# Products of a recurrent loop as four column tiles of 32 outputs

**Profiler page.** The page is one execution under the profiler, slowest core; times in us unless marked ns, Lnnn a source line. Parts: engine busy times, 40 slices in busy tenths (PEclk is TensorE's granted clock), DMA queues, the critical chain, the costliest instruction groups (busy, mean ns, idle before and its releaser), DMA issues.

```text
span 554.8 us, 12875 instructions
## 1 busy us (share of the span) xinstructions
PE 538.5 (97%) x4236; PEld 485.8 (88%) x4246; DVE 272.2 (49%) x1468; ACT 238.2 (43%) x1124; POOL 51.3 (9%) x67
## 2 busy tenths in 40 slices
PE   9999999999999999999999999999999999998991
PEld 6777899999999999999999999999999998656991
DVE  2333355445544554455445544554455456857451
ACT  2333344444444444444444444444444445442550
POOL 3000000000000000000000000000000007002786
PEclk9999999999999999999999999999999999989997
DMA  8950000000000000000000000000000000001443
GB/s 317 339 194 1 0 2 2 2 1 0 0 0 0 0 0 0 0 0 0 0 0 0 0 0 0 0 0 0 0 0 0 0 0 2 1 25 45 74 38 33
DMA packets 9783, 14.93 MB, mean 27 GB/s; under 512 B 2304, under 2 KB 8576, under 8 KB 9120
## 3 DMA queue, kind: packets, MB, share of 16 engines
q1 hardware_dynamic: 7296, 12.80, 6.6%
q0 software_dynamic: 2464, 1.84, 3.0%
HBM read 11.75 MB, written 2.89 MB: 26 GB/s over the span
## 4 chain that ended last, share of the span: by engine, by line
PE 92%; POOL 3%; DVE 2%; issue 1%; ACT 1%; DMA 1%; POOLq 0%; DVEq 0%
PE bank L335 91%; POOL out L329 2%; PE bank L338 1%; DMA xs<-xc_rows,source 1%; DVE conv L964 1%; POOLq L60 0%; ACT xc L750 0%; POOL xs L321 0%; DVE A L864 0%; DVE conv L961 0%; DVE Yg L1011 0%; DVE U L1001 0%; DVE S L1005 0%; DVE Bg L998 0%; ACT Bt L736 0%
## 5 line engine op out<-in xcount | busy, mean ns | idle before, releaser
L335 PE MATMUL bank<-warm 128*128 128x480 bf16 (+1 forms) x558 | 197.8, 370 | 1.6 <-POOL warm L295 1.3
L704 ACT ACTIVATE tr<-bank 128x4 f32<-128x4 f32 x256 | 44.3, 173 | 187.8 <-PE bank L335 187.8
L335 PE MATMUL bank<-w,hT 128*128 128x128 f32 x528 | 113.8, 309 | 0.0
L335 PE MATMUL bank<-yT,w 128*128 128x128 f32 x512 | 113.6, 312 | 0.0
L335 PEld LDWEIGHTS bank<-Q,gws 128*128 128x128 f32 x512 | 95.1, 190 | 10.8 <-DVE Q L893 3.6
L335 PEld LDWEIGHTS bank<-RH,gws 128*128 128x128 f32 x512 | 76.3, 188 | 23.0 <-DVE RH L891 5.3
L674 ACT ACTIVATE hT<-bank,b 128x128 f32<-128x128 f32 x260 | 91.5, 364 | 10.6 <-PE bank L335 10.6
L891 DVE SCALAR_TENSOR_TENSOR RH<-tr,G 128x4 f32<-128x4 f32 x256 | 42.4, 165 | 105.6 <-ACT tr L704 105.5
L335 PE MATMUL bank<-P,gws 128*128 128x4 f32 x512 | 93.8, 254 | 0.0
L335 PE MATMUL bank<-RH,gws 128*128 128x4 f32 x512 | 87.6, 241 | 0.0
L335 PEld LDWEIGHTS bank<-warm 128*128 128x128 bf16 x568 | 79.7, 144 | 6.3 <-issue 3.0
(11 more groups left out here) (179 smaller groups left out, 422.7 us busy)
## 6 DMA issues: line engine op xcount, KB each, us to landing
v<-in_v SPq DMA_DIRECT2D x3, 1536.0 KB, 12.5
w<-in_w SPq DMA_DIRECT2D x2, 2048.0 KB, 11.7
out<-ys SPq DMA_DIRECT2D x1, 896.0 KB, 16.1
xc_rows<-xct SPq DMA_DIRECT2D x1, 516.0 KB, 4.4
out<-acc SPq DMA_DIRECT2D x2, 256.0 KB, 2.5
gw<-in_gw SPq DMA_DIRECT2D x1, 448.0 KB, 3.0
small<-in_small SPq DMA_DIRECT2D x1, 448.0 KB, 6.0
b<-in_b SPq DMA_DIRECT2D x1, 256.0 KB, 14.1
```

The costliest lines, as they stand in the source:

```text
L335: return nc.tensor.matmul(o, lhsT, rhs, start=start, stop=stop, skip_group_check=True)
L704: nc.scalar.activation(tr[:, :], pre[0][:, :, t], ACT.Tanh, scale=0.5).then_inc(r_act, 1)
```

**Old kernel.**

| what | value |
|---|---|
| time, median of three runs | 555.63 us |
| span of the profiled execution | 554.8 us |
| TensorE matmul busy | 538.5 us (97%), 4236 instructions |
| TensorE weight load busy | 485.8 us (88%), 4246 instructions |
| VectorE busy | 272.2 us (49%) |
| ScalarE busy | 238.2 us (43%) |
| TensorE's share of the chain that ended last | 92% |
| mean granted clock, as a share of full speed | 0.990 |
| DMA read and written | 11.75 MB and 2.89 MB |

**Task.**

```python
def step(H, xs):
    xz, xr, xh = xs                       # products of x, known ahead of the loop
    Z = sigmoid(xz + H @ Whz.T + bhz)
    R = sigmoid(xr + H @ Whr.T + bhr)
    H_tilda = tanh(xh + R * H @ Whh.T + bhh)
    H_new = Z * H + (1.0 - Z) * H_tilda
    Y = H_new @ Whq.T + bhq
    return (H_new, Y)
...
h = gelu(expert_in @ W1 + b1)             # first mixture: 8 experts, 128 -> 512 -> 128
y = h @ W2 + b2
```

**Change tried.**

`mm_cols` issues a product as four, each with 32 columns of the stationary operand and 32 output partitions; all products of the loop but the injections of the input products go through it, the fillers too. In block 0 one input product takes the place of the second filler in steps 1 to 21, into two alternating buffers, and ScalarE evacuates one per step. Q's product for the next step is issued ahead of the step's last filler.

```diff
--- before.py
+++ after.py
@@ -52,6 +52,8 @@
 SORTED = TILES + E1 - 2
 CONV = ((0, 64), (64, 128), (128, 192), (192, 224), (224, 256))
 HEAD = 192
+COLS = 32
+XPRODS = 3 * (BLOCKS - 1)
 GRP = 512
 MPG = GRP // P
 
@@ -208,6 +210,7 @@
         ps_h = [bank[3 + k][:, :].rearrange("p (c t) -> p c t", c=HC) for k in range(2)]
         ps_y = bank[5][:, 0:D]
         ps_y2 = (ps_y, bank[2][:, 0:D])
+        ps_x = (bank[5][:, 0:P], bank[6][:, 0:P])
         ps_misc = bank[6]
         ps_warm = bank[7][:, :]
 
@@ -337,19 +340,22 @@
             def transpose(o, x, start=True):
                 return nc.tensor.matmul(o, x, ident, start=start, stop=True, is_transpose=True, skip_group_check=True)
 
+            def mm_cols(o, lhsT, rhs, start=False, stop=False):
+
+                for j in range(0, P, COLS):
+                    last = mm(o[j:j + COLS], lhsT[:, j:j + COLS], rhs, start=start, stop=stop)
+                return last
+
             def keep_warm(n):
 
-                mm(ps_warm[:, 0:n], warm[:, 0:P], warm[:, 0:n], start=True, stop=True)
-
-            def x_products(i):
-
-                pe.wait_ge(in_x, 16)
-                if i >= 2:
-                    pe.wait_ge(xp_done, i - 1)
-                for g in range(3):
-                    last = mm(ps_misc[:, g * P:(g + 1) * P], gw[:, g, :], x_sb[:, i * P:(i + 1) * P],
-                              start=(g == 0), stop=True)
-                last.then_inc(xp_ps, 1)
+                mm_cols(ps_warm[:, 0:n], warm[:, 0:P], warm[:, 0:n], start=True, stop=True)
+
+            def x_product(q):
+
+                k, g = 1 + q // 3, q % 3
+                if q >= 2:
+                    pe.wait_ge(xp_done, q - 1)
+                mm_cols(ps_x[q % 2], gw[:, g, :], x_sb[:, k * P:(k + 1) * P], start=True, stop=True).then_inc(xp_ps, 1)
 
             def inject(g, i):
 
@@ -362,19 +368,19 @@
 
             def y_product(i):
                 pe.wait_ge(g_rdy, i * STEPS + 1)
-                mm(ps_misc[:, 0:P], wq_g, G[:, :, :].rearrange("p b t -> p (b t)"), start=True, stop=True)\
+                mm_cols(ps_misc[:, 0:P], wq_g, G[:, :, :].rearrange("p b t -> p (b t)"), start=True, stop=True)\
                     .then_inc(yt_ps, 1)
 
             def router_product(s):
                 pe.wait_ge(yt_done, s)
-                mm(ps_misc[:, 0:E0], yT[:, :], wg[:, :], start=True, stop=True).then_inc(lg_ps, 1)
+                mm_cols(ps_misc[:, 0:E0], yT[:, :], wg[:, :], start=True, stop=True).then_inc(lg_ps, 1)
 
             def up(s, e, c):
                 if c == 0:
                     pe.wait_ge(gelu_done, gelu_cnt(s, e - 2))
                     if e == 0:
                         pe.wait_ge(yt_done, s)
-                m = mm(ps_h[e % 2][:, c, :], w1[:, e, c * P:(c + 1) * P], yT[:, :], start=(c == 0), stop=True)
+                m = mm_cols(ps_h[e % 2][:, c, :], w1[:, e, c * P:(c + 1) * P], yT[:, :], start=(c == 0), stop=True)
                 if c == HC - 1:
                     m.then_inc(up_ps, 1)
 
@@ -382,7 +388,7 @@
                 if c == 0:
                     pe.wait_ge(gelu_done, gelu_cnt(s, e))
                     pe.wait_ge(acc_done, down_cnt(s, e - behind))
-                m = mm(o, hT[e % 2][:, c, :], w2[:, e, c, :], start=(c == 0), stop=(c == HC - 1))
+                m = mm_cols(o, hT[e % 2][:, c, :], w2[:, e, c, :], start=(c == 0), stop=(c == HC - 1))
                 if c == HC - 1:
                     m.then_inc(down_ps, 1)
 
@@ -398,17 +404,22 @@
 
             def first_side(i, t, half):
 
-                keep_warm(WARM_FIRST)
-                if half == 1 and t % 4 == 1 and t // 4 + 1 < BLOCKS:
-                    x_products(t // 4 + 1)
+                if half == 1 and 1 <= t <= XPRODS:
+                    if t == 1:
+                        pe.wait_ge(in_x, 16)
+                    x_product(t - 1)
+                else:
+                    keep_warm(WARM_FIRST)
+
+            def q_product(n, t):
+                pe.wait_ge(q_rdy, n + 1)
+                mm_cols(pre[0][:, :, t], wr_q, Q4[:, :])
 
             def gru_block(i, side):
                 for t in range(STEPS):
                     n = i * STEPS + t
-                    pe.wait_ge(q_rdy, n + 1)
-                    mm(pre[0][:, :, t], wr_q, Q4[:, :])
                     pe.wait_ge(p_rdy, n + 1)
-                    mm(pre[0][:, :, t], wr_p, P2[:, :]).then_inc(r_pre, 1)
+                    mm_cols(pre[0][:, :, t], wr_p, P2[:, :]).then_inc(r_pre, 1)
 
 
                     if t == 0:
@@ -417,19 +428,22 @@
                     else:
                         side(i, t, 0)
                     pe.wait_ge(g_rdy, n + 1)
-                    mm(pre[1][:, :, t], wz_g, G[:, :, (t - 1) % STEPS]).then_inc(z_pre, 1)
+                    mm_cols(pre[1][:, :, t], wz_g, G[:, :, (t - 1) % STEPS]).then_inc(z_pre, 1)
                     if t == 0 and side is not first_side:
                         y_product(i)
                     elif t == STEPS - 1:
                         pe.wait_ge(r_act, n + 1)
+                        if side is first_side:
+                            pe.wait_ge(xp_done, XPRODS)
                         inject(0, i + 1)
                     else:
                         keep_warm(WARM_A)
                     pe.wait_ge(rh_rdy, n + 1)
-                    mm(pre[2][:, :, t], wh_rh, RH4[:, :], stop=True).then_inc(h_pre, 1)
+                    mm_cols(pre[2][:, :, t], wh_rh, RH4[:, :], stop=True).then_inc(h_pre, 1)
                     if t == 0:
                         side(i, 0, 0)
                     side(i, t, 1)
+                    q_product(n + 1, (t + 1) % STEPS)
                     if t == STEPS - 1:
                         pe.wait_ge(z_act, n + 1)
                         inject(1, i + 1)
@@ -444,6 +458,7 @@
             inject_first(0)
             inject_first(1)
             pe.wait_ge(weights_scaled, 5)
+            q_product(0, 0)
             gru_block(0, first_side)
             pe.wait_ge(in_moe, 16 * N_MOE_IN)
             pe.wait_ge(pool_set, 1)
@@ -658,11 +673,11 @@
         def _(act):
             nc.scalar.preload_act_table_set("gelu_apprx_tanh_and_others")
 
-            def xp_evac(g, k):
-                o = nc.scalar.activation(xp[:, g, k * P:(k + 1) * P], ps_misc[:, g * P:(g + 1) * P], ACT.Identity,
-                                         bias=gb[:, g:g + 1])
-                if g == 2:
-                    o.then_inc(xp_done, 1)
+            def xp_evac(q):
+                k, g = 1 + q // 3, q % 3
+                act.wait_ge(xp_ps, q + 1)
+                nc.scalar.activation(xp[:, g, k * P:(k + 1) * P], ps_x[q % 2], ACT.Identity,
+                                     bias=gb[:, g:g + 1]).then_inc(xp_done, 1)
 
             def gelu(s, e, c, in_loop=False):
                 if c == 0:
@@ -691,11 +706,8 @@
                     gap_tanh(i)
 
             def first_side(i, t):
-                k = t // 4 + 1
-                if t % 4 == 3 and k < BLOCKS:
-                    act.wait_ge(xp_ps, k)
-                    for g in range(3):
-                        xp_evac(g, k)
+                if 2 <= t < 2 + XPRODS:
+                    xp_evac(t - 2)
 
             def gru_block(i, side, late_side):
                 for t in range(STEPS):
```

**Estimate beforehand.** TensorE's in-order list of products with paid weight loads was taken to bound the loop. Steps of 1.46 us issue plus 0.06 us waits, 1.52 against 1.72 us, save 51 us over 256 steps: 504 us, range 470 to 542.

**After the run.** New time over old: 1.052, so slower.

The changed kernel took 583.69 us (median of five runs, 582.16 to 588.16) against 555.63 us: 1.052 times as long, with a 95% interval of 1.049 to 1.056. The profiled execution has a span of 586.3 us.

The account below looks back on a forecast made before the run.

Parts of the forecast that it names:

- What bounds the loop: Recurrent loop, 256 steps of 1.72 us: TensorE's in-order list of six float32 products and two fillers ends them, never idle.
- Tiles overlap instead of queueing: Tail's products in two column tiles: four pairs start 0.21 us after the four ahead, no more than an undivided product needs.
- 26 ns a pair of load and matmul: Least cost of a load and matmul pair, from eight small bfloat16 pairs in the tail that took 0.21 us.
- The chain gains little of its own: Chain through P and RH in each step: little gain, since the last tile's second pass is still the eighth pair.
- the forecast step of 1.52 us: Each loop step after the change: 1.46 us to issue 56 pairs plus 0.06 us of waits, against 1.72 us.
- the issue of 56 pairs: Per loop step, six products of eight pairs and two fillers of four; at 26 ns a pair, 1.46 us.
- Saved: 0.20 us times 256 steps: Whole recurrent loop: 0.20 us less in each of 256 steps, 51 us in all.
- The rival that was named: Loop's float32 pairs cost 35 ns instead of 26: step 1.96 us, about 617 us in all; slower given 0.14.
- Block 0's input products and Q's move ahead of a filler: Block 0 loses its bunched input products, a few microseconds left in the range; Q's move costs nothing.

**Why the prediction was wrong.**

The forecast was 504 us, and 583.69 us were measured. **The main cause is code fetch: the divided products make the loop's code on TensorE too long to stay loaded, and TensorE waits for instructions.** With nothing changed but the hardware loop written out, the same tiles of 32 took 528.77 us, 54.9 us less. With tiles of 64 the same edit took the time from 547.18 to 502.02 us. The kernel before makes the same six branches, with a short body, and has no such stop: the longest wait of this kind in its products is 1.1 us. With the loop written out in both, the tiles of 32 still take 26.8 us more than the tiles of 64, 10.8 us of it in block 0 and the rest in smaller waits for instructions in the blocks behind it.

- *What bounds the loop.* That TensorE's in-order list of products with paid weight loads sets the step of 1.72 us was right for the kernel before. With the tiles an undisturbed step is 1.47 us, and TensorE waits for VectorE in it, 0.28 us before RH's product.
- *Tiles overlap instead of queueing.* Right, and by more than forecast. The eight loads of a product start 7 ns apart, while 26 ns a pair of load and matmul was taken as the least, from products that are not divided. The Trainium skill, "TensorEngine Tiling (Array Packing)", section "Key Properties", states that different tiles can load and multiply in parallel; the trace agrees, with eight loads of 0.11 us inside 0.16 us.
- *The chain gains little of its own.* Wrong. From its first start to its last end RH's product takes 0.24 us instead of 0.34, and P's product no longer stands right behind Q's. That the forecast step of 1.52 us was nearly met is luck: it was added up from the issue of 56 pairs, and what sets the 1.47 us is the chain through ScalarE and VectorE.
- *Saved: 0.20 us times 256 steps.* This is the step that failed. It charged 56 pairs a step with 26 ns each and nothing for bringing their instructions. A pass of the loop grew from 454 weight loads and as many matmuls to 1,795. After the first pass of its loop the kernel before has no instruction packet on record until the loop is over; the changed kernel fetches 16 KB about every 3.8 us there. TensorE's weight loads stand for 94.6 us in which nothing that the profile shows is waited for ("issue"), against 12.7 us.
- *The two prices of the fetch.* At each of six branches back TensorE stands for 4.3 to 4.7 us from load to load, and the clock then is at half: in the kernel with tiles of 64, 0.50 of full over the 6 us behind the first branch. With that, a branch costs 7.5 us, from the two kernels with tiles of 64. Inside a pass there are holes where 256 instructions, 128 loads and 128 matmuls, are used up before the next 256 are there; in the straight kernel with tiles of 32 each of the 37 larger ones ends 1.2 to 1.6 us after the end of a packet. Tiles of 32 written out straight got a packet every 3.66 us, and a third or so of their steps were stretched, so that a block took about 51 us; tiles of 64 needed one every 6.95 us and had no such hole.
- *What a page says of it.* The Trainium skill, "Runtime: NRT & Kernel Launch", section "Instruction fetch mechanics", states that TensorE's instruction memory is 128 KiB, refilled in blocks of 16 KiB, and that a taken branch whose target is not in the current window of two pages waits for a fetch. The trace agrees on the blocks (every packet has 16,384 bytes) and on the wait where the body is long; no run here shows the 128 KiB. It does not agree on two pages for the kernel before: 454 loads and as many matmuls are more than three packets of 256, and its six branches back passed with no packet and no stop. That page calls the cost of crossing a block mostly hidden; in the straight kernel with tiles of 32 it was not, and single holes were 0.5 to 1.2 us from load to load.
- *The rival that was named*, pairs that take 35 ns each to issue and 617 us, had the sign and not the mechanism: the undisturbed step of 1.47 us rules out a pair that is slow to issue.
- *Block 0's input products and Q's move ahead of a filler* were left in the range or said to cost nothing. Without any tile they took the time to 545.70 us, 9.8 us less: 5.5 us in block 0, and 0.03 us in most steps of the loop.

Left open: the length of body that still stays loaded, which lies between the 454 weight loads a pass recorded before and the 901 of tiles of 64. Block 0 of the kernels with tiles of 32 has single steps of 3.5 to 5.2 us while the inputs are still coming in. These waits are of the same kind: they lie 128 loads apart and end 1.2 to 1.6 us after the end of a packet, and in the changed kernel the packets came 6 to 7 us apart up to 31 us. Why they came that late was not tested; the DMA engines were busy throughout from 10 to 30 us.

**What to carry to other kernels.**

Before products are divided in a hardware loop, count the instructions of a pass and look whether the instruction queue is silent while the loop goes round; if the count grows past what stays loaded (here 454 weight loads a pass did, 901 did not), every branch back is paid with a stop and a slow clock. Written out straight, the same code only has to be brought as fast as it is used, and tiles of 64 (one 16 KB packet in 6.95 us) gave 502.02 us where tiles of 32 (one in 3.66 us) gave 528.77 us. Column tiles do shorten small products: with four moving columns, 0.24 us instead of 0.34 us.

**What the runs showed that had not been expected.**

- After one stop of 3.4 us, undivided products stayed at half clock (1.2 GHz, 0.50 granted) for about 310 us, though TensorE was busy in 298.0 of 298.0 us; a step took 3.17 us instead of 1.72. The full clock was back only after the loop had ended. The divided products, in tiles of 32 or of 64, came back to full clock inside the pass after each of their six stops of over 4 us. No run took apart what made the difference.
- A loop body three times as long, with the same products, made the kernel 145 us slower, and nearly all of it is the half clock that began at the stop of one branch.
